# Low-rank and router columns carried by the base product, and the order of the last eight slots

**Trace summary.** One profiled execution on the slowest core, in us unless ns is written; L12 is line 12 of the kernel. 1 busy time (PEld: TensorE's weight loads), 2 busy tenths in 40 slices (PEclk: granted clock), 3 DMA queues, 4 the chain that ended last, 5 costly groups with the idle time before them and its releaser, 6 DMA issues.

```text
span 574.5 us, 8936 instructions
## 1 busy us (share of the span) xinstructions
PE 566.9 (99%) x2782; PEld 474.9 (83%) x2782; DVE 369.2 (64%) x655; ACT 328.9 (57%) x981; POOL 288.6 (50%) x296
## 2 busy tenths in 40 slices
PE   8999999999999999999999999999999999999997
PEld 6888888888888888888888888888888888878885
DVE  3773120477776778667776876676777667778654
ACT  5345466475757665566656466657665566654421
POOL 1558597664766483446525562636283413534331
PEclk9999999999999999999999999999999999999999
DMA  8978746346533653554446345543643536332301
GB/s 286 337 203 239 260 125 237 92 156 193 154 115 102 200 147 87 149 154 144 112 131 188 112 112 154 155 120 101 199 141 88 150 86 211 76 91 57 111 37 56
DMA packets 78258, 84.28 MB, mean 147 GB/s; under 512 B 8434, under 2 KB 51442, under 8 KB 77956
## 3 DMA queue, kind: packets, MB, share of 16 engines
q1 hardware_dynamic: 78212, 83.72, 49.4%
HBM read 54.33 MB, written 29.36 MB: 146 GB/s over the span
## 4 chain that ended last, share of the span: by engine, by line
PE 93%; DVE 4%; ACT 1%; DMA 1%; issue 1%; POOL 0%; SPq 0%; DVEq 0%; ACTq 0%
PE out_ps L1314 29%; PE score_ps L1288 9%; PE qx_ps L1226 5%; PE qx_ps L1225 5%; PE qx_ps L1224 5%; PE att_ps L1224 4%; PE att_ps L1226 4%; PE att_ps L1225 4%; PE qy_ps L1226 4%; PE qy_ps L1225 4%; PE qy_ps L1224 4%; PE score_ps L1224 2%; PE score_ps L1225 2%; PE score_ps L1226 2%; PE qy_ps L1387 2%; PE out_ps L1226 1%
## 5 line engine op out<-in xcount | busy, mean ns | idle before, releaser
L808 ACT ACTIVATE prob<-score_ps,neg_max 128x128 f32<-128x128 f32 x256 | 90.7, 366 | 132.0 <-DVE neg_max L1049 132.0
L564 POOL TENSOR_TENSOR wq_lo<-sum_q,wq_hi 128x256 fp32r<-128x256 f32 x64 | 53.3, 839 | 116.1 <-ACT wq_hi L711 116.0
L1314 PE MATMUL out_ps<-wo_hi,ot_hi 128*128 128x512 f32 x224 | 87.6, 391 | 0.0
L1314 PE MATMUL out_ps<-wo_hi,ot_lo 128*128 128x512 f32 x224 | 87.4, 390 | 0.0
L1314 PE MATMUL out_ps<-wo_lo,ot_hi 128*128 128x512 f32 x224 | 87.1, 389 | 0.0
L564 POOL TENSOR_TENSOR wq_lo<-raw_q,wq_hi 128x256 fp32r<-128x256 f32 x48 | 42.9, 902 | 34.8 <-ACT wq_hi L711 34.8
L1075 DVE SCALAR_TENSOR_TENSOR ot_lo<-att_ps,bias_v,ot_hi 128x512 fp32r<-128x512 f32 x64 | 47.0, 734 | 13.0 <-ACT ot_hi L821 11.6
L821 ACT ACTIVATE ot_hi<-att_ps,bias_v 128x512 fp32r<-128x512 f32 x64 | 44.9, 701 | 18.2 <-PE att_ps L1226 17.2
L985 DVE TENSOR_TENSOR pt_lo<-pt_raw,pt_hi 128x512 fp32r<-128x512 f32 x58 | 50.4, 868 | 6.0 <-ACT pt_hi L711 5.6
L1224 PE MATMUL qx_ps<-xn_hi,wq_hi 128*128 128x512 f32 x128 | 53.0, 414 | 0.0
L1084 DVE TENSOR_TENSOR y<-out_ps,y 128x512 f32<-128x512 f32 x64 | 43.4, 678 | 13.6 <-PE out_ps L1314 12.6
(11 more groups left out here) (202 smaller groups left out, 1360.7 us busy)
## 6 DMA issues: line engine op xcount, KB each, us to landing
pt_kept<-turned SPq DMA_DIRECT2D x256, 64.0 KB, 1.8
pt_raw<-pt_kept SPq DMA_DIRECT2D x64, 256.0 KB, 2.7
raw_q<-in_wq SPq DMA_DIRECT2D x32, 256.0 KB, 3.6
raw_o<-in_wo SPq DMA_DIRECT2D x32, 256.0 KB, 3.6
v_kept<-vst SPq DMA_DIRECT2D x16, 256.0 KB, 4.1
k_kept<-kst SPq DMA_DIRECT2D x12, 256.0 KB, 3.4
ctx_raw<-in_ctx_t SPq DMA_DIRECT2D x8, 256.0 KB, 5.6
raw_v<-in_wv SPq DMA_DIRECT2D x8, 256.0 KB, 5.0
```

Of the source, the lines that this page charges most:

```text
L564: return nc.gpsimd.tensor_tensor(dst, a, b, ALU.subtract)
L808: last = nc.scalar.activation(prob[:, h, :], score_ps[:, par, h * P:(h + 1) * P], ACT.Exp, bias=neg_max[:, par, h:h + 1], accum_out=exp_su ...
L1314: ins = nc.tensor.matmul(out_ps[:, :], s[:, par, cols], m, start=(h == 0 and i == 0), stop=(h == H - 1 and i == 2))
```

**Old kernel.**

| what | value |
|---|---|
| time, median of 3 runs | 575.81 us (575.35 to 576.96) |
| time of the profiled execution | 576.6 us |
| span of the profiled execution | 574.5 us |
| TensorE matmuls, busy | 566.9 us (99% of the span) |
| TensorE weight loads, busy | 474.9 us (83%) |
| VectorE, busy | 369.2 us (64%) |
| ScalarE, busy | 328.9 us (57%) |
| GpSimd, busy | 288.6 us (50%) |
| granted TensorE clock in each of 40 slices | 9 tenths or more |
| chain of waits that ended last | TensorE 93%, VectorE 4% |

**Computes.**

```python
x = x + xattn(layernorm(x), ctx, Wq, bq, Wkv, bkv, Wo, bo)
h = layernorm(x)
y = h @ W_base.T + b_base
z = einsum("bth,erh->bter", h, lora_A[active])            # 4 experts of rank 8
logits = (h @ router_W.T + router_b)[..., active]         # 4 columns
alpha = softmax(log(prior[active] + 1e-12) + logits)
x = x + y + einsum("bteo,bte->bto", einsum("bter,eor->bteo", z, lora_B[active]) * 2.0, alpha)
```

**Change tried.** The layer's weights for low rank and router (36 columns, `az`) are split into a high and a low part too, and laid beside the first 256 columns of the base weights. For batches 0 to 5 the base product is then made in two halves (`base_riding`): 12 matmuls of 292 columns, which give the low-rank and router columns with them, and 12 of 256 columns. `lora_in` is left for batches 6 and 7 alone. `lora_out` of batches 0 to 5 is two matmuls of 256 columns.

The last slots are ordered anew. The transpose of a batch comes one slot later, in slot `58 + b`, in the same slot as its base product; the turning of the gated values and the low-rank output come in the slot after. In a slot all plain fp32 work (scores, `turn_za`, `turn_x2`) comes first, and the base product stands between the second and third head of the projection. Statistics and norm on VectorE are one slot later as well. The base product of batch 5, and everything of batches 6 and 7, come after the last projection. The blocks of `xn_hi` and `xn_lo` are renumbered to make place. The diff, cut to its core:

```diff
+RIDING = B - 2
+HALF_W = HID // 2
...
+        wide = HALF_W + JR + E_ACT
+        wa_hi, wa_lo = [xn[:, 0:3, :, :].rearrange("p k c n -> p (k c n)")[:, 0:C * 2 * wide].rearrange(
+            "p (c k n) -> p c k n", c=C, k=2) for xn in (xn_hi, xn_lo)]
+        x2_hi = [xn_hi[:, 3 + i, 0, :].rearrange("p (c n) -> p c n", c=C) for i in range(2)]
+        x2_lo = [xn_lo[:, 3 + i, 0, :].rearrange("p (c n) -> p c n", c=C) for i in range(2)]
...
-            turn, mix = u - (UNITS - B + 1), u - (UNITS - B + 2)
-            return (turn if 0 <= turn < B else None), (mix if 0 <= mix < B else None)
+
+            row = u - (UNITS - B + 2)
+            return (row if 0 <= row < RIDING else None), (row - 1 if 0 < row < RIDING else None)
...
+        def rides(b):
+            return b is not None and b < RIDING
+
+        def base_bank(b):
+
+            if rides(b):
+                return qy_ps[:, :, 0:HALF_W]
+            return score_ps[:, 1, :] if b == RIDING else qy_ps[:, 1, :]
+
+        def low_rank_ps(b):
+
+            return qy_ps[:, 0, HALF_W:wide] if rides(b) else qx_ps[:, 1, 0:JR + E_ACT]
...
-                    act.wait_ge(lora_in_done, b)
+                if b > RIDING:
+                    act.wait_ge(lora_in_done, b - RIDING)
+                if b >= 2:
+                    act.wait_ge(ffn_done, b - 1)
...
+            def add_ffn(b):
+                dve.wait_ge(ffn_done, b + 1)
+                if rides(b):
+                    row = y[:, b, :].rearrange("p (k n) -> p k n", k=2)
+                else:
+                    row = y[:, b, :]
+                nc.vector.tensor_tensor(row, base_bank(b), row, ALU.add).then_inc(out_added, 1)
...
+                if done is not None:
+                    za_low(done)
+                    add_ffn(done)
+                if LAST + 1 < u < UNITS:
+                    row_stats(u - LAST - 1, u - LAST - 1)
+                    row_aggr(u - LAST - 1, 1, B + u - LAST - 1)
                 if unit(u + 3):
                     normalise(u + 3)
+                if LAST + 1 < u < UNITS:
+                    second_norm(u - LAST - 1)
+                if row is not None and u < UNITS - 1:
+                    gate_logits(row)
+                if unit(u + 3):
                     turn_blocks(u + 3)
                 if u == -1:
                     pt_low(1)
                 if unit(u) and projects_first(u) and u != LAST:
                     add_y(u)
-                if mix is not None:
-                    za_low(mix)
                 if unit(u + 1) and u != LAST:
                     ot_low(u + 1)
                 if u == LAST - 3:
                     bias_rows()
                 if u == LAST + 1:
                     b_low()
+                if row is not None and u < UNITS - 1:
+                    gate_inputs(row)
                 if unit(u) and not projects_first(u):
                     add_y(u)
                 if LAST < u < UNITS:
                     dve.wait_ge(y_added, u + 1)
-                    row_stats(u - LAST, u - LAST)
-                if turn is not None:
-                    gate_logits(turn)
-                if LAST < u < UNITS:
-                    row_aggr(u - LAST, 1, B + u - LAST)
-                if mix is not None:
-                    dve.wait_ge(ffn_done, mix + 1)
-                    nc.vector.tensor_tensor(y[:, mix, :], qy_ps[:, mix % 2, :], y[:, mix, :],
-                                            ALU.add).then_inc(out_added, 1)
-                if turn is not None and turn < B - 2:
-                    gate_inputs(turn)
-                if LAST <= u < UNITS:
-                    second_norm(u - LAST)
-                if turn is not None and turn >= B - 2:
-                    gate_inputs(turn)
+                if u == LAST:
+                    second_norm(0)
+            row_stats(B - 1, B - 1)
+            row_aggr(B - 1, 1, 2 * B - 1)
+            gate_logits(RIDING - 1)
+            second_norm(B - 1)
+            gate_inputs(RIDING - 1)
+            za_low(RIDING - 1)
+            gate_logits(RIDING)
+            gate_inputs(RIDING)
+            add_ffn(RIDING - 1)
+            za_low(RIDING)
+            gate_logits(RIDING + 1)
+            add_ffn(RIDING)
+            gate_inputs(RIDING + 1)
+            za_low(RIDING + 1)
+            add_ffn(RIDING + 1)
...
-            def project(u):
+            def project(u, of=range(H)):
 
                 g, b = divmod(u, B)
                 par = u % 2
-                pe.wait_ge(otlo_stored, u + 1)
-                pe.wait_ge(y_added, u) if u else pe.wait_ge(*job_freed(3))
-                for h in range(H):
+                if of[0] == 0:
+                    pe.wait_ge(otlo_stored, u + 1)
+                    pe.wait_ge(y_added, u) if u else pe.wait_ge(*job_freed(3))
+                for h in of:
...
+            def base_riding(b):
+
+                pe.wait_ge(wb_lo_done, C)
+                pe.wait_ge(az_lo_done, 1)
+                if b:
+                    pe.wait_ge(out_added, b)
+                else:
+                    pe.wait_ge(bsel_stored, 3)
+                pe.wait_ge(x2hi_stored, b + 1)
+                for k, width in enumerate((wide, HALF_W)):
+                    dst = qy_ps[:, k, 0:width]
+                    for c in range(C):
+                        for m in (wa_hi, wa_lo):
+                            nc.tensor.matmul(dst, x2_hi[b % 2][:, c, :], m[:, c, k, 0:width],
+                                             start=(c == 0 and m is wa_hi), stop=False)
+                    pe.wait_ge(x2lo_stored, b + 1)
+                    for c in range(C):
+                        ins = nc.tensor.matmul(dst, x2_lo[b % 2][:, c, :], wa_hi[:, c, k, 0:width],
+                                               start=False, stop=c == C - 1)
+                    if k == 0:
+                        ins.then_inc(rode, 1)
+
             def base_high(b):
-
-                pe.wait_ge(wb_lo_done, C)
-                if b >= 2:
-                    pe.wait_ge(out_added, b - 1)
+                if b == RIDING:
+                    pe.wait_ge(exped, UNITS)
+                else:
+                    pe.wait_ge(out_added, RIDING)
                 pe.wait_ge(x2hi_stored, b + 1)
                 for c in range(C):
-                    for m in (wb_hi, wb_lo):
-                        nc.tensor.matmul(qy_ps[:, b % 2, :], x2_hi[b % 2][:, c, :], m[:, c, :],
-                                         start=(c == 0 and m is wb_hi), stop=False)
+                    for m in (wa_hi, wa_lo):
+                        nc.tensor.matmul(base_bank(b), x2_hi[b % 2][:, c, :], m[:, c, :, 0:HALF_W],
+                                         start=(c == 0 and m is wa_hi), stop=False)
 
             def base_low(b):
 
                 pe.wait_ge(x2lo_stored, b + 1)
                 for c in range(C):
-                    nc.tensor.matmul(qy_ps[:, b % 2, :], x2_lo[b % 2][:, c, :], wb_hi[:, c, :],
+                    nc.tensor.matmul(base_bank(b), x2_lo[b % 2][:, c, :], wa_hi[:, c, :, 0:HALF_W],
                                      start=False, stop=False)
 
             def lora_out(b):
                 pe.wait_ge(zat_stored, b + 1)
                 pe.wait_ge(bsel_stored, 3)
-                nc.tensor.matmul(qy_ps[:, b % 2, :], za_stack[:, :], b_stack, start=False,
-                                 stop=True).then_inc(ffn_done, 1)
+                if rides(b):
+                    for k in range(2):
+                        ins = nc.tensor.matmul(qy_ps[:, k, 0:HALF_W], za_stack[:, :],
+                                               b_stack[:, k * HALF_W:(k + 1) * HALF_W], start=False, stop=True,
+                                               skip_group_check=True)
+                    ins.then_inc(ffn_done, 1)
+                else:
+                    nc.tensor.matmul(base_bank(b), za_stack[:, :], b_stack, start=False,
+                                     stop=True).then_inc(ffn_done, 1)
 
             for u in ALL_SLOTS:
-                turn, mix = ffn_batches(u)
+                row, done = ffn_batches(u)
                 for v in scored_in(u):
                     scores(v)
                 if u == LAST - 1:
@@ -1409,33 +1505,45 @@
                 if u == LAST + 1:
                     lora_weights(2)
                     lora_select()
-                if mix is not None:
-                    base_high(mix)
-                    if turn is not None and u >= UNITS:
-                        turn_x2(turn)
-                    base_low(mix)
-                    if u >= UNITS:
-                        turn_za(mix)
+                if done is not None:
+                    turn_za(done)
+                if row is not None:
+                    turn_x2(row)
                 for g, i in slot_products(u):
                     product(g, i)
                 for n in LATE_JOBS.get(u, ()):
                     job(n)
                 if unit(u) and projects_first(u):
                     project(u)
```

(124 more changed lines are left out.)

**Effect.** Change in run time: +0.67%.

| what | before | after |
|---|---|---|
| time, median | 575.66 us (575.35 to 576.96) | 579.82 us (577.34 to 581.30) |
| ratio to before, 95% interval | | 1.0067 (1.0040 to 1.0094) |
| time of the profiled execution | 576.6 us | 577.34 us |
| its span | 574.5 us | 575.1 us |
| mean granted TensorE clock of the profiled execution | 1.0 | 0.997 |

The change made the kernel slower, by 0.67%. The clock of the executions after was 0.993 to 0.997. The profiled one is the fastest of them, so its trace shows less than the median lost.

The account below looks back on a forecast made before the run. The prediction took TensorE to bound the kernel from slot 58 on. Its terms, -4.9 + 2.5 - 1.0 - 0.7 + 0.3 = -3.8 us, led to a forecast of 572.1 us, range 569.8 to 575.8.

Parts of the forecast that it names:

- The low-rank columns ride for less than their own product cost: TensorE, rows 0 to 5: removing six low-rank products saves 4.9 us, halves at 3.2 us a row add 2.5 us.
- The way named to the other side: Base-product halves: weight loads hold passes near 0.19 us, 10.7 us more, about 580 us; no own chance, slower overall 0.10.
- VectorE, which now waits for the low-rank output early in each slot: Last slots: VectorE's wait for the low-rank output could stretch slots; no size or own chance, slower overall 0.10.
- Plain fp32 work in one run per slot, to save 1.0 us: TensorE, six slots: three fp32-to-fp32r changes a slot become one, each holding a successor 0.31 instead of 0.233 us; saves 1.0 us.
- One slot more for the norm should remove about 0.7 us: First rows: TensorE waits for the norm, 0.5 us in one place; a slot more removes about 0.7 us in all.
- Only new waits count; I allow 0.3 us: Tail after the last projection: base product and transpose moved in also leave earlier slots, so only new waits add, 0.3 us.

**Why the prediction was wrong.**

A slot is the stretch that holds the projection of one of the 64 units, and row `b` is the work of batch `b` in the feed-forward layer beside the last slots. The main cause: the new order left TensorE without work twice, 3.5 us ahead of the attention of unit 59 and 1.8 us behind the last projection, and after either wait the clock could fall to half. The change as it is took 579.82 us against 575.66 us before. With row 0 one slot earlier and the gate of row 5 ahead of the norm of row 7, and all else of the change kept, it took 572.6 us at a clock of 0.999 to 1.0. Either reordering alone gave 577.34 and 576.65 us. The prediction was 572.1 us (its sum, from 575.81 us, gives 572.0). That the kernel with both reorderings comes so near to it is in part luck, as two terms of the sum were off in opposite directions.

- **The low-rank columns ride for less than their own product cost: right, and more so than predicted.** The prediction put 3.2 us for a row of the base product with them, against 2.79 us without and 0.81 us for the product taken out. The row took 3.03 us, so each row saves 0.57 us, 3.4 us in six rows, where the sum had 2.4 us.
- **The way named to the other side, halves bound by their weight loads at 0.19 us: did not happen.** They passed at 0.134 and 0.118 us. By the Trainium skill, "TensorE: Matmul & The Clock Gate", section "Back-to-back issue gap", a single gap at the full clock grows with the columns plus a small fixed part, which gives an estimate of 124 and 109 ns here; the trace has some 8% more, and the measurement decides. Nor did VectorE, which now waits for the low-rank output early in each slot, stretch the slots: they became shorter.
- **Plain fp32 work in one run per slot, to save 1.0 us: this term was mis-sized.** A slot without scores, from one step to the same step of the next, went from 8.06 to 7.44 us, one with scores from 8.91 to 8.39 us. That is 0.62 and 0.52 us less, and the low-rank columns alone make 0.57 us of it. So about nothing is left for the order of the fp32 work, where the prediction had 0.17 us a slot. In a slot without scores two matmuls, and not three, held their successor for 0.31 us or more before, and one does after.
- **"One slot more for the norm should remove about 0.7 us": this step failed.** The small waits for the norm did go. But the step looked only at the wait that was moved away and not at the one that the moved work had been hiding. The attention weights of unit 59 need 7.9 us from VectorE through DRAM, ScalarE and GpSimd. Before, they arrived at 513.88 us, and the base product of row 0 filled the time until then; behind the attention it hid nothing, and TensorE stood still for 3.5 us. With row 0 put back ahead of the attention the wait was gone, and no wait over 0.5 us took its place.
- **"Only new waits count; I allow 0.3 us" for the tail: this step failed too.** From the end of the last projection to the end of the last addition took 11.2 us before and 18.0 us after. With both reorderings it took 15.1 us: about 3.9 us are the work that was moved there. The other 2.9 us are the wait of 1.8 us for VectorE's order and the slower matmuls behind it. Putting the gate of row 5 first removed that wait and brought back 0.3 us of it.
- **The granted clock was not in the sum at all.** Behind the second wait eight matmuls of the base product of row 6 took 2.99 us, most of them at 1.2 GHz; with added matmuls in the waits, at 2.4 GHz, they took 1.94 us. In two variants that kept the first wait, half a projection took 2.56 us behind it instead of 1.39 us. Over the executions of the changed kernel the mean clock was 0.993 to 0.997; as an estimate, 0.003 to 0.007 of a span of 575 us is 1.7 to 4.0 us. By the Trainium skill, same page, section "HAM oscillation — how this bites in real kernels", a wait for a DMA between stretches of matmuls lets the clock fall, so that the next stretch starts slow. Two traces agree: 3.7 and 3.8 us without a matmul came ahead of the 2.56 us. But the trace of the change kept the full clock behind 3.5 us, and lost it behind 1.8 us.

Counted from the start of the addition of unit 56 to the end of the last addition, the traces took 70.3 us before, 72.5 us after, and 67.4 us with both reorderings. So the change as it is lost 5.1 us of this stretch to waits and clock in its fastest execution. With added matmuls in both waits and the clock full throughout, the stretch took 71.1 us: so, as an estimate, about 1.4 us of the 5.1 us are the clock, and the other 3.7 us the two waits, less what came back elsewhere.

What stays open is the scatter. With 13 and 7 idle matmuls put into the two waits the clock stayed at 0.998 or more in most executions, but the time still ran from 576.52 to 581.29 us, with 579.07 us at full clock. One source lies ahead of everything that was changed: in the traces of the kernel before and of the one with matmuls added in the second wait alone, the first matmuls of 512 columns follow each other at 0.43 us until 11.1 and 10.6 us, and in the trace of the change, but for one wait, at 0.23 us from 6.0 us on. The first addition to `y` came at 127.92, 127.70 and 126.27 us. So the traced execution before was 1.7 us behind that of the change by then, which its mean clock of 1.000 does not show. That is why a stretch is compared above and not the whole spans. Only one execution of each kernel was traced. What the slower ones lost, and how the median's loss divides between waits and clock, is not shown.

**What to carry to other kernels.**

Before moving work later on the engine that sets the time, ask what ended just after it: if a transfer with a way of several microseconds landed there, the work was its cover, and the wait appears in full once the work has left. On an engine that takes its work in the order of the code, as VectorE did here, put the short chain that the busy engine waits for ahead of long work that is needed later. And a wait on TensorE of a few microseconds in the last slots is to be priced with the slow matmuls that can follow it.

**What the runs showed of the hardware.**

- The clock fell behind a single wait of 1.9 us, the one behind the last projection: with the first wait taken out, the trace has a clock of 0.90 in 555 to 560 us, 0.50 in 560 to 565 us and 0.92 in the 5 us behind, and the eight matmuls of 512 columns took 3.57 us instead of 1.94.
- Whether and where the clock fell was not the same each time: behind a first wait of 3.5 us it stayed at 1.00 in the trace of the change, behind waits of 3.7 and 3.8 us in the traces of two variants it fell. Executions of one kernel, the change as it is, had mean clocks from 0.993 to 0.997.
- The start differed too: matmuls of 512 columns began 0.43 us apart until 11.1 us in the trace before, and 0.23 us apart from 6.0 us on in the trace of the change.
- Kernels that kept one of the two waits ranged over 2 to 5 us. The one with both reorderings ranged over 0.4 us, but in four executions only; the kernel before, which has neither wait, ranged over 1.6 us in six executions and 3.2 us in 25.
